# Two expert columns of the second tile fetched row by row, by SyncE and by ScalarE

**Trace summary.** One profiled execution on the slowest core, in us unless ns is written; L12 is line 12 of the kernel. 1 busy time (PEld: TensorE's weight loads), 2 busy tenths in 40 slices (PEclk: granted clock), 3 DMA queues, 4 the chain that ended last, 5 costly groups with the idle time before them and its releaser, 6 DMA issues.

```text
span 10564.0 us, 170298 instructions
## 1 busy us (share of the span) xinstructions
PE 6660.9 (63%) x20046; PEld 3880.6 (37%) x20046; DVE 8235.4 (78%) x43111; ACT 3854.1 (36%) x10954; POOL 7875.7 (75%) x8205
## 2 busy tenths in 40 slices
PE   5666666666666666666666566666666666666663
PEld 3333333333333333333333333333333333333331
DVE  6778877777777778777787787777778777777783
ACT  2333333333333333333333333333333333333332
POOL 2777777777777777777777777777777777777777
PEclk7777777777777777777777777777777777777776
DMA  1333333333333333333333333333333333333333
GB/s 45 106 106 106 106 106 106 107 106 106 107 106 106 106 106 106 106 106 107 106 106 106 106 106 106 106 106 106 106 107 106 106 106 106 106 106 106 106 105 100
DMA packets 448096, 1103.78 MB, mean 104 GB/s; under 512 B 150127, under 2 KB 184238, under 8 KB 446958
## 3 DMA queue, kind: packets, MB, share of 16 engines
q0 software_dynamic: 393920, 1076.63, 35.6%
q1 hardware_dynamic: 53038, 17.77, 0.7%
HBM read 1085.34 MB, written 8.45 MB: 104 GB/s over the span
## 4 chain that ended last, share of the span: by engine, by line
POOL 59%; issue 21%; DVE 11%; PE 7%; DVEq 1%; DMA 1%; ACT 0%; POOLq 0%; SPq 0%; ACTq 0%; PEldq 0%
POOL ring L436 59%; DVE half_i L1147 2%; DVE half_s L1142 1%; DVE ring L1223 1%; DMA ring<-table,x_index 1%; PE ps_mix L645 1%; DVE best_p L1173 1%; DVE expert L1191 1%; PE ps_wide L608 1%; PE ps_pair L636 1%; PE ps_tr L487 1%; PE ps_wide L526 1%; PE ps_wide L493 0%; DVEq L890 0%; DVE masked_v L1185 0%
## 5 line engine op out<-in xcount | busy, mean ns | idle before, releaser
L436 POOL DMA_INDIRECT ring<-table,x_index x8192 | 7867.4, 960 | 2603.7 <-issue 2483.7
L645 PE MATMUL ps_mix<-ring,cst 128*128 128x512 f32 x4096 | 2482.5, 763 | 1100.0 <-ACT ring L807 1100.0
L807 ACT ACTIVATE ring<-ring,value 128x128 f32<-128x128 f32 x8192 | 2450.9, 387 | 877.8 <-DVE value L1230 877.8
L1223 DVE SCALAR_TENSOR_TENSOR ring<-ring,x_expert 128x128 f32<-128x128 f32 x8192 | 1832.2, 286 | 558.2 <-DMA ring<-table,x_index 553.2
L645 PEld LDWEIGHTS ps_mix<-ring,cst 128*128 128x128 f32 x4096 | 998.8, 254 | 2375.6 <-ACT ring L807 1217.9
L487 PE MATMUL ps_tr<-cst,xhat 128*128 128x128 f32 x512 | 157.4, 406 | 1426.9 <-DVE xhat L973 1426.8
L567 PE MATMUL ps_wide<-masked_v,weights 128*128 128x272 f32 x4096 | 951.2, 393 | 10.4 <-DVE ring L951 9.2
L567 PEld LDWEIGHTS ps_wide<-masked_v,weights 128*128 128x128 f32 x4096 | 779.3, 190 | 200.0 <-issue 33.3
L802 ACT ACTIVATE gelu<-dot 128x16 f32<-128x16 f32 x512 | 108.4, 212 | 1647.0 <-DVE ring L1223 1646.2
L1223 DVE DVE_READ_ACCUMULATOR ring<-ring,x_expert 128x1 f32 x8192 | 658.6, 80 | 0.0
L487 PEld LDWEIGHTS ps_tr<-cst,xhat 128*128 128x128 f32 x512 | 71.8, 187 | 1554.5 <-DVE xhat L973 1539.4
(11 more groups left out here) (210 smaller groups left out, 10355.0 us busy)
## 6 DMA issues: line engine op xcount, KB each, us to landing
emb_rows<-emb SPq DMA_DIRECT2D x15872, 0.5 KB
ring<-table,x_index POOLq DMA_INDIRECT x8192, 2.8
out<-out_rows SPq DMA_DIRECT2D x128, 64.0 KB
w_sb<-w POOLq DMA_DIRECT2D x2, 512.0 KB, 6.0
b_row<-ids_safe SPq DMA_DIRECT2D x62, 1.0 KB
ring<-wq POOLq DMA_DIRECT2D x1, 512.0 KB, 7.9
ring<-keysT POOLq DMA_DIRECT2D x1, 512.0 KB, 8.6
ring<-wblk SPq DMA_DIRECT2D x1, 256.0 KB
```

The lines of the kernel that those rows point to most:

```text
L436: pool.indirect_dma_start(out=ring[:, g % RING, s, :, :].rearrange("p a d -> p (a d)"), out_offset=None, in_=table, in_offset=bass.Indirec ...
L645: mm = pe.matmul(ps_mix[:, :, :], ident, ring[:, g % RING, 4 * n:4 * n + 4, 1, :], start=(first and n == 0), stop=(g % (GROUPS // TILES) = ...
L807: ins = act.activation(ring[:, g % RING, s, 1, :], ring[:, g % RING, s, 1, :], ACT.Copy, scale=value[:, g % RING, s:s + 1])
L1223: ins = dve.scalar_tensor_tensor(row, row, 1.0, x_expert[:, t, :], ALU.mult, ALU.mult, accum_out=dot[:, g % 2, s:s + 1])
```

**Old kernel.**

- time, median of 3: 10593.74 us (10592.5 to 10597.53)
- time of the profiled execution: 10565.79 us
- its span: 10564.0 us
- granted TensorE clock: 0.747
- PE, busy: 6660.9 us (63%)
- VectorE (DVE), busy: 8235.4 us (78%)
- ScalarE (ACT), busy: 3854.1 us (36%)
- GpSimd (POOL), busy: 7875.7 us (75%)
- GpSimd's share of the chain that ended last: 59%, and 21% "issue"

**Computes.**

```python
def _L0_ffn_ref(queries, Wq, bq, keys, w_down_embed, w_up_embed):
    ...
    qh = qh.reshape(-1, H, 2, HALF)
    sub_scores = jnp.einsum('nhcf,hcef->nhce', qh, keys)
    s, idx = jax.lax.top_k(sub_scores, K)
    all_scores = (s[:, :, 0, :, None] + s[:, :, 1, None, :]).reshape(-1, H, K * K)
    all_idx = (idx[:, :, 0, :, None] * E + idx[:, :, 1, None, :]).reshape(-1, H, K * K)
    best_s, best_pos = jax.lax.top_k(all_scores, K)
    indices = jnp.take_along_axis(all_idx, best_pos, axis=-1)
    w_down = w_down_embed[indices]
    w_up = w_up_embed[indices]
    x = jnp.einsum('nd,nhkd->nhk', q_tok, w_down)
    x = jax.nn.gelu(x)
    vals = x * jax.nn.softmax(best_s, axis=-1)
    out = jnp.einsum('nhk,nhkd->nd', vals, w_up)
    return out.reshape(N, T, D)
h = _L0_tok_ref(x, ...)          # 2 reversible layers, LSH attention, from emb[x] + pos
h = h + _L0_attn_ref(_layernorm(h, axis=-1), ...)
h = h + _L0_ffn_ref(_layernorm(h, axis=-1), ...)
```

**Modification.** The last two columns of group 7 (columns 62 and 63 of the second tile) are no longer gathered by GpSimd: its last group has 14 gathers. Column 63 is fetched by SyncE and column 62 by ScalarE, with one DMA of 1 KB for each of the 128 rows. They land in a buffer of their own, `side_rows`. VectorE multiplies the two columns of numbers by 1,024, the bytes of a row; each engine writes its column to DRAM, reads it back as one line and loads the numbers into registers, SyncE 32 at a time (it was 16 for the embeddings) and ScalarE 16 at a time. Embedding and expert rows are addressed in a flat view of bytes, by the number as it is; the embedding numbers are multiplied by 512 once at the start. ScalarE issues its rows in eight pieces of 16 at fixed places of `head` and `tail`. SyncE issues its 128 expert rows after group 7 of the batch before is mixed, and waits for the embeddings in between. VectorE waits for all rows of a column before that column's dot product. TensorE sums group 7 with matmuls over 4, 4, 4, 2 and 2 columns. Three buffers share places with others to make room.

```diff
@@ -55,7 +56,12 @@
...
 KEY_BITS = 14
-IDS_AT_ONCE = 16
+IDS_AT_ONCE = 32
+EMB_BYTES = 4 * P
+ROW_BYTES = 8 * P
+SIDES = ((GROUPS - 1, GROUP - 2), (GROUPS - 1, GROUP - 1))
+SIDE_ACT, SIDE_SP = SIDES
+ACT_AT_ONCE = 16
 GATHERED_FIRST = 2
...
@@ -103,6 +109,10 @@
...
     ids_safe = nc.dram_tensor("ids_safe", (batches, SEQ), I32, kind="Internal").ap()
+    side_safe = nc.dram_tensor("side_safe", (1, P), I32, kind="Internal").ap()
+    act_safe = nc.dram_tensor("act_safe", (1, P), I32, kind="Internal").ap()
+    emb_flat = emb.rearrange("(a v) d -> a (v d)", a=1).bitcast(U8)
+    table_flat = table.rearrange("(a v) d -> a (v d)", a=1).bitcast(U8)
     with ExitStack() as ctx:
...
@@ -144,6 +154,7 @@
...
         emb_rows = sb("emb_rows", [P, TILES, P])
+        emb_bytes = emb_rows[:, :, :].bitcast(U8)
         y1 = sb("y1", [P, TILES, P])
...
@@ -213,6 +224,11 @@
...
         ring = sb("ring", [P, RING, GROUP, 2, P])
+        side_rows = sb("side_rows", [P, len(SIDES), 2, P])
+        act_bytes, side_bytes = (side_rows[:, n, :, :].rearrange("p a d -> p (a d)").bitcast(U8) for n in range(len(SIDES)))
+        side_index = sb("side_index", [P, len(SIDES)], I32)
+        side_line = ids_rows[0:1, :]
+        act_line = ids_col[0:1, :]
...
@@ -233,6 +249,9 @@
...
         ps_pair = [ctx.enter_context(nc.psum_tensor(f"ps_pair{n}", [P, 512], F32)) for n in range(2)]
+        def slot(g, s):
+            return side_rows[:, SIDES.index((g, s)), :, :] if (g, s) in SIDES else ring[:, g % RING, s, :, :]
...
@@ -265,6 +284,14 @@
...
         ids_fetched = sig("ids_fetched", 16)
+        side_saved = sig("side_saved", 16)
+        side_fetched = sig("side_fetched", 16)
+        side_part = [sig(f"side_part{n}", 16 * IDS_AT_ONCE // 2) for n in range(2 * P // IDS_AT_ONCE)]
+        side_here = sig("side_here", 1)
+        act_saved = sig("act_saved", 16)
+        act_fetched = sig("act_fetched", 16)
+        act_part = [sig(f"act_part{n}", 16 * ACT_AT_ONCE) for n in range(P // ACT_AT_ONCE)]
+        scalar_passed = sem("scalar_passed")
         y1_made = sig("y1_made", 1)
...
@@ -309,7 +336,7 @@
...
         index_ready = [sig(f"index_ready{t}", 1) for t in range(TILES)]
-        gathered = [[sig(f"gathered{g}_{half}", 16 * GROUP // 2) for half in range(2)] for g in range(GROUPS)]
+        gathered = [[sig(f"gathered{g}_{half}", 16 * (GROUP // 2 - len(SIDES) * (g == SIDE_SP[0] and half == 1))) for half in range(2)] for g in range(GROUPS)]
         slots_free = sig("slots_free", GROUPS)
...
@@ -362,47 +389,92 @@
...
                 sp.dma_start(ids_line[:, :], ids_safe[bass.ds(it, 1), :]).then_inc(ids_fetched.sem, 16)
+            def read_numbers(line, first, most):
+                _, numbers = nc.values_load_multi_w_load_instructions(
+                    line[:, first:first + IDS_AT_ONCE], engines=(mybir.EngineType.SP,),
+                    min_val=0, max_val=most, skip_runtime_bounds_check_because="the vector engine made them from clamped numbers")
+                return numbers
+            def embed_rows(it, t, parts):
+                for part in parts:
+                    first = part * IDS_AT_ONCE
+                    here = emb_part[t * (P // IDS_AT_ONCE) + part]
+                    for n, number in enumerate(read_numbers(ids_line, t * P + first, (vocabulary - 1) * EMB_BYTES)):
+                        sp.dma_start(emb_bytes[first + n:first + n + 1, t, :], emb_flat[:, bass.ds(number, EMB_BYTES)]).then_inc(here.sem, 16)
+            def embeddings_here(it):
+                for here in emb_part:
+                    sp.wait_ge(here.sem, here.at(it - GATHERED_FIRST, here.per))
+                sp.sem_inc(emb_here.sem, 1)
+            def save_numbers(it):
+                sp.wait_ge(index_ready[1].sem, index_ready[1].at(it, 1))
+                sp.dma_start(side_safe.rearrange("a p -> p a"), side_index[:, 1:2]).then_inc(side_saved.sem, 16)
+            def fetch_numbers(it):
+                sp.wait_ge(side_saved.sem, side_saved.at(it, 16))
+                sp.dma_start(side_line, side_safe).then_inc(side_fetched.sem, 16)
+            def expert_rows(it, parts):
+                for part in parts:
+                    first = part * IDS_AT_ONCE
+                    for n, number in enumerate(read_numbers(side_line, first, (table.shape[0] - 1) * ROW_BYTES)):
+                        here = side_part[2 * part + 2 * n // IDS_AT_ONCE]
+                        sp.dma_start(side_bytes[first + n:first + n + 1, :], table_flat[:, bass.ds(number, ROW_BYTES)]).then_inc(here.sem, 16)
+            def expert_here(it):
+                for here in side_part:
+                    sp.wait_ge(here.sem, here.at(it, here.per))
+                sp.sem_inc(side_here.sem, 1)
+            parts = range(P // IDS_AT_ONCE)
+            def embeddings(it, stores):
                 sp.wait_ge(ids_fetched.sem, ids_fetched.at(it - GATHERED_FIRST, 16))
                 sp.sem_inc(sync_passed, 1)
-            def embed_rows(it, t):
-                for part in range(P // IDS_AT_ONCE):
-                    first = part * IDS_AT_ONCE
-                    _, numbers = nc.values_load_multi_w_load_instructions(
-                        ids_line[:, t * P + first:t * P + first + IDS_AT_ONCE], engines=(mybir.EngineType.SP,),
-                        min_val=0, max_val=vocabulary - 1, skip_runtime_bounds_check_because="the vector engine clamped them")
-                    here = emb_part[t * (P // IDS_AT_ONCE) + part]
-                    for n, number in enumerate(numbers):
-                        sp.dma_start(emb_rows[first + n:first + n + 1, t, :], emb[bass.ds(number, 1), :]).then_inc(here.sem, 16)
-            def embeddings_here(it):
-                for here in emb_part:
-                    sp.wait_ge(here.sem, here.at(it - GATHERED_FIRST, 16 * IDS_AT_ONCE))
-                sp.sem_inc(emb_here.sem, 1)
+                embed_rows(it, 0, parts)
+                if stores:
+                    store(it - 3, 1)
+                save_numbers(it - 2)
+                embed_rows(it, 1, parts[:2])
+                fetch_numbers(it - 2)
+                embed_rows(it, 1, parts[2:])
+            def side_column(it, wait_embeddings=True, wait_slot=True):
+                if wait_slot:
+                    sp.wait_ge(slots_free.sem, slots_free.at(it, 0) + RING)
+                sp.wait_ge(side_fetched.sem, side_fetched.at(it, 16))
+                sp.sem_inc(sync_passed, 1)
+                expert_rows(it, parts[:1])
+                if wait_embeddings:
+                    embeddings_here(it + 2)
+                expert_rows(it, parts[1:])
+                expert_here(it)
+                store(it, 0)
...
             sp.wait_ge(y1_made.sem, y1_made.at(1, 1))
+            sp.sem_inc(sync_passed, 1)
             fetch_ids(2)
-            for t in range(TILES):
-                embed_rows(2, t)
-            embeddings_here(2)
-            store(0, 0)
+            embeddings(2, False)
             with sp.Fori(1, batches - 2) as i:
+                fetch_ids(i + 2)
+                side_column(i - 1)
                 sp.wait_ge(y1_made.sem, y1_made.at(i + 1, 1))
                 sp.sem_inc(sync_passed, 1)
-                fetch_ids(i + 2)
-                embed_rows(i + 2, 0)
-                store(i - 1, 1)
-                embed_rows(i + 2, 1)
-                embeddings_here(i + 2)
-                store(i, 0)
+                embeddings(i + 2, True)
+            side_column(batches - 3)
             store(batches - 3, 1)
             for it in (batches - 2, batches - 1):
-                for t in range(TILES):
-                    store(it, t)
+                save_numbers(it)
+                fetch_numbers(it)
+                side_column(it, wait_embeddings=False)
+                store(it, 1)
             for t in range(TILES):
...
@@ -433,6 +505,8 @@
...
                     for s in range(GROUP):
+                        if (g, s) in SIDES:
+                            continue
                         pool.indirect_dma_start(
...
@@ -641,9 +715,13 @@
...
                 pe.wait_ge(scaled.sem, scaled.at(it, g + 1))
-                for n in range(GROUP // 4):
-                    mm = pe.matmul(ps_mix[:, :, :], ident, ring[:, g % RING, 4 * n:4 * n + 4, 1, :],
-                                   start=(first and n == 0), stop=(g % (GROUPS // TILES) == GROUPS // TILES - 1 and n == GROUP // 4 - 1))
+                rows = GROUP - len(SIDES) if g == SIDE_SP[0] else GROUP
+                for n in range(0, rows, 4):
+                    k = min(4, rows - n)
+                    mm = pe.matmul(ps_mix[:, 0:k, :], ident, ring[:, g % RING, n:n + k, 1, :],
+                                   start=(first and n == 0), stop=(g % (GROUPS // TILES) == GROUPS // TILES - 1 and n + 4 == rows))
+                if rows < GROUP:
+                    mm = pe.matmul(ps_mix[:, 4 - len(SIDES):4, :], ident, side_rows[:, :, 1, :], start=False, stop=True)
```

(51 more changed lines are left out.)

**Outcome.** New time over old: 1.0215, so slower.

| | before | after |
|---|---|---|
| time, median of 4 | 10593.12 us | 10815.95 us (10806.05 to 10844.25) |
| time of the profiled execution | 10565.79 us | 10844.25 us |
| its span | 10564.0 us | 10842.4 us |
| ratio to before, 95% interval | | 1.0215 (1.0202 to 1.0228) |
| granted TensorE clock | 0.747 | 0.73 |

The account below looks back on a forecast made before the run. GpSimd was to set the pace, 10,432 us if nothing else bound; of its 162 us saving, VectorE's delays beyond its slack left 80 to 95 us. Forecast: 10,500 us, between 10,425 and 10,810.

Parts of the forecast that it names:

- GpSimd sheds 2.53 us a batch: On GpSimd: two gathers fewer a batch save 2.53 us, 162 us over 64 batches, giving 10,432 us if nothing else binds.
- SyncE's 384 rows fit at 0.31 us each: On SyncE: 384 single-row issues a batch take about 120 us at 0.31 us each; up to 0.41 us would fit.
- Pieces 1 and 2: On ScalarE, between the first and second scaling: 10 us in a gap of 5.6, delaying the attention matmuls some 4 us.
- pieces 3 and 4: On ScalarE, meeting idle stretches of 1.32 and 4.73 us: some 3 to 4 us lost on the way to the attention output.
- VectorE has 8.6 us of slack: VectorE's waits for gathers, 553.2 us over 64 batches; less 2.5 for the shorter GpSimd batch, 6.1 absorb its 7 to 8 lost.
- 1.2 to 1.5 us of the gain remain: Per batch: 1 to 1.5 us of GpSimd's 2.5 are lost again; the rest, over 64 batches, gives 80 to 95 us.
- The way to the other side: VectorE's loop: rows at 0.38 to 0.40 us make it the bound, about 10,800 us; any slowdown over 0.2%: chance 0.40.

**Why the prediction was wrong.**

The prediction was 10,500 us, a gain of 0.9%; measured were 10815.95, a loss of 2.15%. **The main cause** is where ScalarE issues its first 64 rows, in four pieces of 16. A piece holds it 5.25 to 5.6 us, and the four stand where TensorE and VectorE wait for what ScalarE does next. VectorE's loop then takes longer than GpSimd's, and GpSimd waits for expert numbers (531.2 us, before 115.1). With the same pieces moved to places where ScalarE idles the kernel takes 10456.82 us, 1.13% less than the kernel before beside it (a second cause, named below, went away with them there); without ScalarE's part it takes 10503.04, 0.64% less, with that second cause still in place.

Point by point:

- *GpSimd sheds 2.53 us a batch, 162 us in all, if nothing else binds.* Right in size: 1.265 us a gather, 159.5 us of gathers a batch. It was never collected. Even with the pieces moved only 113.9 us came, since then SyncE, with 146 us of row issues and its waits, is in 72% of the chain that ended last.
- *SyncE's 384 rows fit at 0.31 us each.* They cost 0.380, and still fit; with ScalarE's part taken out the kernel gained 0.64%.
- *Pieces 1 and 2 delay the first heads by 4 us, pieces 3 and 4 the attention output by 3 to 4: 7 to 8 us together.* Nearly right as a sum, in the batch read closely: from the scaling of group 0 to the first head 5.36 us more, from there to the attention output 3.04, together 8.40. Pieces are 5.25 to 5.6 us long, not 5, and with the load of their numbers one begins 6.7 us after the other. But the first of the two sums had a second cause beside the pieces.
- *VectorE has 8.6 us of slack, less 2.5 for the shorter GpSimd batch, so 6.1 absorb the loss and 1.2 to 1.5 us of the gain remain.* **This step failed**, on both sides. The 8.6 was the wait for gathers of the whole execution, 553.2 us, over 64 batches. 132.0 us of it lay behind the loop, at the kernel's end, where they absorb nothing; in the loop's 60 full passes, one batch each, it was 6.84 us a pass, of which 6.45 were used up. And the loss is not 7 to 8: over the same passes VectorE's other waits grew by 10.96 us, 4.7 of them up to the last head, 3.0 at the attention output and 3.2 in places further on that the prediction put at nothing. 10.96 less 6.45 is 4.5 us a pass slower, the measured difference of the profiled execution (3.5 in the median). Slack and loss were both forecast at about 8 us and their difference decides the sign, so an error of 2 us in either was enough. Of the 3.2 us further on, 1.5 went when pieces 3 and 4 were moved (read in nine passes), so they too follow from the pieces. What makes the rest is open: TensorE was busy 6837.2 us instead of 6660.9, at a granted clock of 0.73 instead of 0.747, and no run takes this apart.
- *Unforeseen: the saving of SyncE's numbers, the second cause.* To read its column of expert numbers as one line SyncE first writes it to DRAM, 128 writes of 4 bytes. They go out 3.5 to 4.9 us before the second of two waits that VectorE has behind the jump back in its loop, and that wait is 4.78 us on the mean instead of 0.94; within one such wait the DMA engines were 91% busy and moved 54 GB/s, against 36% and 113 GB/s at the same place before. In the changed kernel it hides: it runs beside pieces 1 and 2, and with the saving and the store ahead of it sent 12 us later the kernel still took 10785.87 us (ratio 1.0208 against 1.0215). With pieces 1 and 2 moved it comes to the fore: 10707.47 us with the saving in place (ratio 1.0113), 10474.52 with it later (0.9908). Of these two, repairing one isn't enough. Moving pieces 3 and 4 alone is: 10547.22 us, 0.42% below before, and a pass with the long wait still in it took 162.0 us, as before the change.
- *The way to the other side: a row of 0.38 to 0.40 us makes VectorE's loop the bound, at 166 us a batch and 10,800 us.* This is what came, the bound and the time (10815.95 us): a row with its loads took 0.380 us on SyncE and, with a piece every 6.7 us, 0.42 on ScalarE. Its terms were not those measured, a loss of 12.5 us against a slack of 8.6 where the traces show 11.0 against 6.4, so that the time fits so well is partly luck. It was given less weight than the estimate of 0.31 us a row, which rested on no measured row of the new form.

**What to carry to other kernels.**

DMA issues with addresses from registers are work of the engine that issues them, though no busy time shows them: 16 rows were 5.3 us of ScalarE, to be placed like an operation of that length, where the engine idles longer than that and nobody waits for its next result. Count a slack in the passes of the loop where it can be used and not as a total over the execution (here a quarter of the total lay at the end), and expect two delays on parallel paths to hide each other: when taking one away changes nothing, take it away again with the other gone. A small transfer isn't free because it is small: 128 writes of 4 bytes held up all other DMA traffic for some 6 us, so when they go out is part of their cost.

**What the runs showed of the hardware.**

- VectorE waits twice behind the jump back in its loop, without a releaser, in every batch before: 3.1 us at once, and on the mean 0.94 us two steps of its threshold search later. That looks like the fetching of instructions, as the first wait begins at the jump and the second comes a fixed number of instructions on; no run shows it directly. The Trainium skill, "Runtime: NRT & Kernel Launch", section "Instruction fetch mechanics", says that a taken branch to code outside the window held forces a fetch by DMA before execution goes on, and that crossing a block is mostly hidden. The trace agrees on the first (3.1 us at the jump); if the second wait is such a crossing, it isn't hidden here, with 0.6 us at the least.
- The second wait grows to 4.78 us on the mean (3.1 to 7.1) when a DMA of 128 single 4-byte writes was issued 3.5 to 4.9 us before it began, and not by a store of 64 KB at the same place (0.92 us). In the kernel without ScalarE's part, the six batches with the saving less than 1.7 us ahead kept a wait of 1.05 to 1.72 us, and of the 55 others all but three had over 2.5.
- Those writes hold up all other DMA traffic. In the changed kernel the engines moved 105 GB/s in the stretch from 4 to 2 us before SyncE's saving was issued, and 49 GB/s at a busy share of 93% from 6 to 8 us after it (means of 60 batches); after ScalarE's own saving, which has no store beside it, 40 GB/s at 78%, against 114 before it. Where only SyncE's saving was sent 12 us later, the fall came 12 us later too, to 44 GB/s. Within the wait of 5.32 us in the profile after, GpSimd's gather packets of 4 KB took 1.14 us on the mean, against 0.21 from 5055 to 5060 us, and one 8 KB packet of the instruction queue took 3.03 us. That VectorE's second wait is the wait for such a packet fits this, but is not shown: the trace doesn't tie a packet to an engine.
- The Trainium skill, "DMA: Bandwidth & Descriptors", section "Rules for kernel authors", says that a pattern whose last dimension isn't contiguous becomes one descriptor for each element. The trace agrees: each saving of a column left 128 packets of 4 bytes. ScalarE's own saving of that kind, issued at 5040.86 us, was complete only at 5048.26, 7.4 us later, and ScalarE waited the last 1.6 us for it.
- A row DMA with its address in a register takes 0.33 us of the issuing engine without the loads (16 in 5.25 us on ScalarE), 0.38 with them on SyncE and 0.42 on ScalarE (pieces of 16 begin 6.7 us apart), against 0.487 where the row number still had to be scaled and numbers came 16 at a time.
- ScalarE's issues start while its own earlier activations are still running: rows went out at 5063.69 us, before the scaling of group 0 had ended at 5065.57.
